# The first expert's weight split moved from VectorE to ScalarE and GpSimd in a fused attention and expert layer

### What does this kernel compute?

```python
# attention: layernorm(x) as queries, ctx as keys and values
u = einsum('hbqd,hbkd->hbqk', q, k) * scale / sqrt(d_k)
attn = softmax(where(mask, -inf, tanh(u) * exp(log_C)))
x = x + tanh(g_xattn) * (heads(attn @ v) @ W_out.T)
# experts: layernorm(x) as n
top_w, top_idx = top_k(n @ W_gate, 2); top_w = softmax(top_w)
for e in range(8):
    h = gelu(n @ W_in[e] + b_in[e]); y = h @ W_out[e] + b_out[e]
    out = out + combine[..., e, None] * y
x = x + tanh(g_ffn) * out
```

### What was edited?

DVE's function `first_weights`, called in steps 3 to 7, goes. ACT makes the cast of the first expert's first weights at the end of step 2 and that of its second weights at the end of step 4, each in one instruction of 128x2048. POOL makes the four subtractions, 128x1024 each, one in each of steps 4 to 7, between the choice of batch b-2 and the reciprocal root of batch b-1. The copies of the biases stay on DVE in step 7, at the same place. The semaphore `w_split` is now signalled by POOL.

```diff
--- before.py
+++ after.py
@@ -374,9 +374,26 @@
                         if between is not None and k == 0 and s == 0:
                             rstd(between, mv1, ve1, mv1_done, ve1_done, rstd1, rstd1_done)
 
+            def first_low(piece):
+
+                c = piece % 2
+                if piece < 2:
+                    pool.wait_ge(w_in_high, 1)
+                    raw, high, low = w_in_raw[0][:, c, :], w_in_sb[0][:, 0, c, :], w_in_sb[0][:, 1, c, :]
+                else:
+                    pool.wait_ge(w_out_high, 1)
+                    half = slice(c * HP, (c + 1) * HP)
+                    raw, high, low = (w_out_raw[0][:, half, :], w_out_sb[0][:, 0, half, :],
+                                      w_out_sb[0][:, 1, half, :])
+                ins = pool.tensor_tensor(low, raw, high, ALU.subtract)
+                if piece == 3:
+                    ins.then_inc(w_split, 1)
+
             def step(b):
                 if 0 <= b - 2:
                     choice(b - 2)
+                if 4 <= b < B:
+                    first_low(b - 4)
                 if 0 <= b - 1 < B:
                     rstd(b - 1, mv2, ve2, mv2_done, ve2_done, rstd2, rstd2_done)
                 if 0 <= b - 2:
@@ -521,6 +538,12 @@
                     queries(b + 1)
                 if b < B:
                     weigh(b, 1)
+                if b == 2:
+                    act.wait_ge(w_in_in[0], 16)
+                    act.activation(w_in_sb[0][:, 0, :, :], w_in_raw[0][:, :, :], ACT.Copy).then_inc(w_in_high, 1)
+                if b == 4:
+                    act.wait_ge(w_out_in[0], 16)
+                    act.activation(w_out_sb[0][:, 0, :, :], w_out_raw[0][:, :, :], ACT.Copy).then_inc(w_out_high, 1)
                 if b == B - 1:
                     keep_values(b)
 
@@ -713,29 +736,6 @@
             def b_in_of(e, i):
                 dve.tensor_copy(b_in_now[i][:, :], b_in_sb[:, bass.ds(e, 1), :].squeeze(1)).then_inc(b_in_done, 1)
 
-            def first_weights(b):
-
-                if b == 3:
-                    dve.wait_ge(w_in_in[0], 16)
-                    dve.tensor_copy(w_in_sb[0][:, 0, :, :], w_in_raw[0][:, :, :]).then_inc(w_in_high, 1)
-                if b == 4:
-                    dve.wait_ge(w_out_in[0], 16)
-                    dve.tensor_copy(w_out_sb[0][:, 0, :, :], w_out_raw[0][:, :, :]).then_inc(w_out_high, 1)
-                    dve.wait_ge(w_in_high, 1)
-                if b in (5, 6):
-                    c = b - 5
-                    dve.tensor_tensor(w_in_sb[0][:, 1, c, :], w_in_raw[0][:, c, :], w_in_sb[0][:, 0, c, :], ALU.subtract)
-                if b == 7:
-                    dve.wait_ge(bias_in, 32)
-                    for e in range(EARLY):
-                        b_in_of(e, e)
-                    dve.wait_ge(w_out_high, 1)
-                    for c in range(2):
-                        half = slice(c * HP, (c + 1) * HP)
-                        ins = dve.tensor_tensor(w_out_sb[0][:, 1, half, :], w_out_raw[0][:, half, :],
-                                                w_out_sb[0][:, 0, half, :], ALU.subtract)
-                    ins.then_inc(w_split, 1)
-
             def half_of_w_in(i, c):
                 return [w[:, bass.ds(c, 1), :].squeeze(1) for w in (w_in_raw[i], w_in_sb[i][:, 0, :, :], w_in_sb[i][:, 1, :, :])]
 
@@ -798,7 +798,10 @@
                     norm1(b + 2)
                 if b + 1 < B:
                     low_query(b + 1)
-                first_weights(b)
+                if b == B - 1:
+                    dve.wait_ge(bias_in, 32)
+                    for e in range(EARLY):
+                        b_in_of(e, e)
                 if 0 <= b - 1 < B:
                     residual(b - 1)
                 if 0 <= b - 2:
```

### Where does the old version spend its time?

The page is one execution under the profiler, slowest core; times in us unless marked ns, Lnnn a source line. Parts: engine busy times, 40 slices in busy tenths (PEclk is TensorE's granted clock), DMA queues, the critical chain, the costliest instruction groups (busy, mean ns, idle before and its releaser), DMA issues.

```text
span 351.7 us, 9511 instructions
## 1 busy us (share of the span) xinstructions
PE 322.6 (92%) x3364; PEld 300.7 (85%) x3364; DVE 260.0 (74%) x706; ACT 195.3 (56%) x369; POOL 135.0 (38%) x181
## 2 busy tenths in 40 slices
PE   7599987998898699999999999999999999999980
PEld 7467776676667699999999999999999999999980
DVE  2766887986797595558987798898789887975560
ACT  1698887778776524652564356336633663366330
POOL 2433376756565643331243123312331343033302
PEclk9699999999999989999999999999999999999997
DMA  6999742255137424375285294482339233223212
GB/s 177 321 275 306 251 144 101 78 177 203 62 107 238 169 93 91 62 223 141 30 245 131 69 273 62 120 241 30 62 94 265 30 60 76 43 34 60 48 15 30
DMA packets 35309, 46.03 MB, mean 131 GB/s; under 512 B 3151, under 2 KB 31055, under 8 KB 35151
## 3 DMA queue, kind: packets, MB, share of 16 engines
q1 hardware_dynamic: 24456, 30.57, 28.9%
q0 software_dynamic: 7088, 9.51, 15.5%
q10 hardware_dynamic: 3735, 5.55, 5.1%
HBM read 29.49 MB, written 16.13 MB: 130 GB/s over the span
## 4 chain that ended last, share of the span: by engine, by line
PE 60%; DVE 13%; issue 7%; ACT 7%; POOL 6%; DMA 5%; DVEq 2%; POOLq 0%
PE bank L1130 25%; PE bank L1144 18%; PE bank L1152 9%; DMA slot_rows<-pay,slot_i 4%; ACT probs L500 3%; PE bank L971 3%; POOL slot_rows L370 3%; DVE hid_parts L869 2%; ACT probs L490 2%; POOL rstd L350 2%; DMA x_all<-x 1%; DVE bn L586 1%; PE bank L1014 1%; PE bank L1046 1%; PE bank L996 1%
## 5 line engine op out<-in xcount | busy, mean ns | idle before, releaser
L558 ACT ACTIVATE hid_parts<-bank,b_in_now 128x256 fp32r<-128x256 f32 x152 | 66.2, 506 | 113.1 <-PE bank L1130 113.0
L442 POOL DMA_INDIRECT out<-y_sb,dest_i x38 | 63.5, 1670 | 154.1 <-DVE y_sb L885 148.3
L1130 PE MATMUL bank<-xs_t,w_in_sb 128*128 128x256 f32 x912 | 112.0, 281 | 0.0
L1130 PEld LDWEIGHTS bank<-xs_t,w_in_sb 128*128 128x128 f32 x912 | 109.4, 188 | 0.0
L1144 PE MATMUL bank<-w_out_sb,hid_parts 128*128 128x256 f32 x608 | 78.1, 287 | 2.9 <-DVE base L697 2.9
L1144 PEld LDWEIGHTS bank<-w_out_sb,hid_parts 128*128 128x128 f32 x608 | 74.8, 192 | 3.2 <-DVE base L697 3.2
L869 DVE TENSOR_TENSOR hid_parts<-hid,hid_parts 128x512 fp32r<-128x512 f32 x76 | 51.8, 687 | 24.5 <-ACT hid L558 24.5
L558 ACT ACTIVATE hid<-bank,b_in_now 128x256 f32<-128x256 f32 x152 | 66.8, 518 | 0.0
L1152 PE MATMUL bank<-w_out_sb,hid_parts 128*128 128x256 f32 x304 | 39.8, 282 | 0.3 <-DVE hid_parts L869 0.2
L370 POOL DMA_INDIRECT slot_rows<-pay,slot_i x32 | 34.1, 1067 | 10.6 <-issue 7.0
L1152 PEld LDWEIGHTS bank<-w_out_sb,hid_parts 128*128 128x128 f32 x304 | 37.5, 188 | 0.8 <-DVE hid_parts L869 0.7
(11 more groups left out here) (127 smaller groups left out, 366.0 us busy)
## 6 DMA issues: line engine op xcount, KB each, us to landing
w_in_raw<-w_in SPq DMA_DIRECT2D x6, 1024.0 KB, 5.7
w_out_raw<-w_out SPq DMA_DIRECT2D x6, 1024.0 KB, 9.7
xs<-slot_rows SPq DMA_DIRECT2D x20, 260.0 KB, 2.7
slot_rows<-pad SPq DMA_DIRECT2D x17, 260.0 KB, 5.6
w_in_raw<-w_in ACTq DMA_DIRECT2D x2, 1024.0 KB, 7.3
out<-x_all SPq DMA_DIRECT2D x8, 256.0 KB
w_out_raw<-w_out ACTq DMA_DIRECT2D x2, 1024.0 KB, 9.4
keys_raw<-keys_dram SPq DMA_DIRECT2D x8, 240.0 KB, 10.3
```

The source lines that it names most:

```text
L442: pool.indirect_dma_start(out=out, out_offset=bass.IndirectOffsetOnAxis(ap=dest_i[:, s:s + 1], axis=0), in_=y_sb[:, s, :], in_offset=None, ...
L558: ins = act.activation(out[:, 2 * m + k, :], HB[m][:, k * SLOT:(k + 1) * SLOT], ACT.Gelu, bias=b_in_now[i][:, 2 * m + k:2 * m + k + 1])
L1130: ins = pe.matmul(HB[m // 2][:, (m % 2) * SLOT:(m % 2 + 1) * SLOT], w_in_sb[i][:, w_part, c, m * P:(m + 1) * P], xs_t[:, x_part, c, :], st ...
```

### How long did it take before?

| what | value |
|---|---|
| time, median of 3 | 354.15 us |
| profiled execution, its own time | 353.65 us |
| its span | 351.7 us |
| mean granted TensorE clock | 0.978 |
| TensorE busy | 322.6 us (92%) |
| VectorE (DVE) busy | 260.0 us (74%) |
| ScalarE (ACT) busy | 195.3 us (56%) |
| GpSimd (POOL) busy | 135.0 us (38%) |

### Faster or slower?

The edit hardly moved the run time (-0.48%).

The changed kernel takes 353.42 us (median of 20 runs, 349.32 to 357.28), the kernel before 354.0 us on the same chip (20 runs, 352.54 to 358.42). The ratio is 0.9952, 95% interval 0.993 to 0.9974: by this ratio faster by 0.5%, about 1.7 us. The ratio leaves out executions that lay over 1.5% above the fastest of their kernel (7 of the 20 of the changed kernel, from 354.65 us up), the medians hold all; the means over all 20 of each are 353.68 and 354.58 us, only 0.25% apart.

A forecast was written before the change was run, and what follows sets the result against it. The prediction took a loop through DVE, POOL, the sends' landing, PE and ACT as the limit until about 121 us, then PE. 4.5 us off, about 2.5 given back on POOL: 2 us faster, 352.2 us, range 349.4 to 354.6.

The forecast's parts named there:

- A loop sets the end, not one engine.: Attention steps: DVE, POOL, sends' landing, PE and ACT follow one another in a loop until PE is the limit from 121 us.
- At most 4.5 us can leave; step 3's cast stood beside.: DVE pieces directly ahead of a residual, 1.22, 1.13 and 2.11 us, can leave the path; step 3's cast was beside it.
- About 2.5 us are given back on POOL.: POOL's subtractions, up to 2.2 us each before the reciprocal root, lose the gain in steps 4 and 5.
- ACT's casts fit, the first overhangs by some tenths.: ACT's new casts cost 1.90 us each; the second fits 2.21 us of idle time, the first overhangs by some tenths.
- The way to the other side: POOL's subtractions slow beside DVE to 3.5 us or more each, delaying each send; ends near 356 us; slower by over 1%: 0.08.

### Why the prediction held, and which of its terms was wrong

The changed kernel is 0.5% faster (ratio 0.9952, 0.993 to 0.9974; about 1.7 us), where 2 us were forecast; the means over all executions lie 0.9 us apart. The main cause: 4.5 us of weight splitting on DVE (1.22, 1.13 and 2.11 us in steps 4, 6 and 7) lay on the loop of the attention steps and left it. In the changed kernel's profile the chain of waits has none of them, and the reciprocal root that POOL takes once in each step begins 2.53 us earlier in step 7 (98.84 against 101.37 us). With the subtractions moved back alone (casts on ACT, subtractions on DVE) the way from step 4's root to step 7's took 35.31 us, before the change 35.21, with it 33.53. The other half alone (casts on DVE, subtractions on POOL) took 35.81 us, but there PE's granted clock fell to 0.50 on the way, after sends that landed late. Where no landing lies between, profiles agree: from step 6's root to step 7's it took 11.00 to 11.02 us in the three kernels with these subtractions on DVE, and 10.54 to 10.56 in four of the five without (10.97 in the one with the fallen clock).

That the sum came so near is in part luck. It was to be 4.5 us less 2.5 given back on POOL. By step 7 some 2 us had been given back, most of it not on POOL, and another 1.5 us were lost behind step 7, where the prediction had nothing.

- **"A loop sets the end, not one engine."** Held, but the sends' landing, which the loop had without a time, has a large share in it. Taken with the 1 MB bias load issued a step earlier in both kernels, which keeps that load off the loop, the change moved PE's second product for the first tile from 120.13 to 117.53 us and the median from 351.95 to 349.13 us, a ratio of 0.9934.
- **"At most 4.5 us can leave; step 3's cast stood beside."** Held, and the reason is now known. Step 3's cast of 1.22 us gained only 0.28, because the sends of step 2 landed beside the bias load and DVE had to wait until 55.55 us with the cast and 55.27 without. With the bias load moved, no landing is waited for there, and DVE's normalising of step 3 begins at 54.27 and 53.67 us. Step 7's root is then 3.61 us earlier, not 2.53, but this isn't step 3's cast: at step 4's root the lead was 0.89 us, without the move 0.85. The rest comes between the roots of steps 5 and 6, where DVE waited 1.24 us for step 4's sends in the kernel before and 0.23 in the changed one. How far step 3's cast counts stays open: the changed kernel's profiled execution was 0.7 us behind the other in step 2 already (root at 41.55 against 40.85 us).
- **"About 2.5 us are given back on POOL."** This is the term that was wrong. A subtraction took 2.38 us, a little above the estimate of at most 2.2 (which doesn't follow from the row named for it: 0.29 us for 128 elements is 2.3 for 1,024, not 1.1). But POOL gave back some 0.7 us, in step 4, where the subtraction ended that much after DVE's statistics (65.3 against 64.6 us). In step 5 it ended 0.8 us after them, but there the landing of step 4's sends came later still. With the subtractions cut to two columns, the way from step 4's root to step 7's was shorter by only 0.4 us (33.16 against 33.53). The prediction also had the gain lost in steps 4 and 5 and 1 us each kept in steps 6 and 7. The lead was 0.28 us after step 2's sends had landed, and grew by 0.57 to step 4's root, 0.33 to step 5's, 0.89 to step 6's and 0.46 to step 7's. The rest was given back elsewhere. In step 7 DVE, freed of 2.11 us, waited 1.36 us for PE's projection. And after step 7 the load of the first tile took 4.90 us (96.90 to 101.80; before, one issued at 98.96 was there by 102.5, when PE began on it without a wait); PE waited 1.16 us for it, and of 2.53 us at step 7 only 1.02 reached PE's second product for the first tile. The write that followed this load isn't what slowed it: put later, it left the load at 4.51 us. No run took the load's delay away by itself.
- **"ACT's casts fit, the first overhangs by some tenths."** Held: they took 1.92 us each, the tanh behind the first began 0.4 us later (41.99 against 41.56 us), the one behind the second earlier than before (65.83 against 66.68).
- **The way to the other side, "POOL's subtractions slow down beside DVE".** It is the other engine that stops. POOL's took 2.35 to 2.40 us in every profile; some DVE operations that met one waited for it: a normalising of 0.73 us took 2.80, and a tensor_scalar of 128x2 took 0.84 us in place of 0.14. Others didn't: the residual (0.74 us) and the statistics (0.76 us) ran beside the subtraction of step 4 in their usual times. The Trainium skill, page "SBUF — State Buffer", section "Who interferes with whom", says that the two engines share a port pair, that whoever issues first holds it for its whole instruction, and that a tensor_scalar or cast can want it; the traces agree that either can wait, as POOL's small power took 1.81 us beside DVE's cast before the change, but that power began 0.55 us ahead of the cast (62.57 against 63.12 us), so who comes first isn't borne out there. The Trainium skill's page "GPSIMD Engine Reference", section "Elementwise — side-by-side cycle accounting", has 4.5 us for an addition of 2048 columns on POOL and 2.3 on DVE, so half of each as an estimate for 1024; the traces agree with 2.38 and 1.22 us.

What the profile of one execution hid: the change has a bad case. When the sends of step 2 land a little later, PE idles longer for them, its granted clock falls to half in the next microseconds, and DVE's normalising slides into POOL's subtraction. In an execution with the change's order of work in these steps this cost 3 us by step 4 (root at 68.39 against 65.31 us). With the subtractions cut to two columns the clock fell too, and the root came at 66.31; so I estimate 1 us for the clock and 2 for the meeting with POOL. How many executions take that way wasn't counted. With the bias load out of the way the six timed runs of the change lay between 348.21 and 351.71 us, without it twenty lay between 349.32 and 357.28; but the kernel before, whose POOL has no subtractions, narrowed too, from 352.54 to 358.42 (20 runs) to 350.47 to 354.29 (11 runs).

### What carries over to other kernels?

When work is taken off an engine that is part of a loop, count only the pieces that the chain of waits shows ahead of the next wait, and then ask of each step what comes last instead: here it was a landing in step 3, POOL in step 4, another landing behind step 5's statistics, PE in step 7 and a load behind it. The landing in step 3 swallowed most of what was won ahead of it, and moving a bulk load out of its way (0.6% by itself here) was worth as much as the change. Before work goes to POOL, see which DVE operations run at that time, since a normalising that met a subtraction here waited out the whole POOL instruction (2.80 us in place of 0.73). And compare marks step by step in several profiles: a lead at the end can come from another step than the one that was changed.

### What did the runs show of the hardware beyond that?

A wait of PE for step 2's sends of 1.7 to 2.2 us (busy 2.45 of the 4 us ahead of the fall in one run) was followed by a fall of the granted clock to 0.50 in four profiles; in two others PE waited 1.39 and 1.57 us at the same place and the clock stayed at 1.00. At two other places a fall to 0.50 followed waits of 1.82 us (subtractions alone on POOL, from 86 us) and 1.85 us (the changed kernel with the bias load moved, from 110 us).

The load of the first tile that took 4.90 us had a long tail. DMA queues in the changed kernel by packets, MB and share of 16 engines; first 99.0 to 99.5 us:

```profile
q1 hardware_dynamic: 180, 0.18, 101.0%
```

then 100.0 to 100.5 us:

```profile
q1 hardware_dynamic: 4, 0.00, 6.1%
```

After most of it had come, packets trickled for over a microsecond at about 6% of the engines' time, one engine of 16. At the start of the load, from 96.9 to 98 us, a packet of the instruction queue had come by, and in the other two profiles with such a tail (the change with the write put later, and with the subtractions cut to two columns) one came during the load. That it holds up one engine's share of the load is an inference that no run tests and one profile speaks against: with the subtractions alone on POOL such a packet came during the load too (105.0 to 105.5 us), and that load had landed 2.7 us after its issue. The packet of the changed kernel, 96.9 to 98 us:

```profile
q8 instruction: 1, 0.02, 12.4%
```
